# Alternating buffer halves, earlier products on GpSimd, and another route for the down weights and one tile's statistics

## The diff under test

- half(s) numbers all pairs and down sets of a stage in one row, and buffers alternate along it; the waits for rows, stores and first loads follow it.
- In the first stage, raw loads and conversions of gate and up sets happen in tile 1 alone, and all of them are stored there as bf16. Down weights are loaded raw in tile 1 and not stored; in tile 2, GpSimd's queue casts them from HBM to HBM in 32 chunks, one per gate or up set, without subtracting 128. Down sets of tile 2 and of the second stage load these and ScalarE subtracts 128 each time.
- Tile 2's statistics are taken at the start, after tile 1's, from 16 loads into 4 buffers of their own (x1), with ScalarE's squares between its casts; those of the attention stay where they were.
- The attention's rows in tile 2's last down sets get a second pair of buffers (xw), which lie on the attention's weight buffers 2 and 3.
- M * R1 and R1 + 1 move from the start of pool_out into pool_softmax, and the first two rows for the output projection load once the last scores are done.

```diff
--- before.py
+++ after.py
...
+def half(s):
+
+
+    k = SLICE + s.i if s.kind == "d" else s.i - s.sl * SLICE
+    return ((2 * s.ti + s.sl) * (SLICE + NDC // 2) + k) % 2
...
+        F.x1 = [at(f"x1{i}", [128, TF], BF16, 122880 + i * 2048) for i in range(4)]
+        F.xw = [at(f"xw{i}", [128, TF], F32, 40960 + i * 4096) for i in range(2)]
...
     def raw(self, s):
-        return self.p == 0 and (s.ti == 0 or STORE(s))
+        return self.p == 0 and s.ti == 0
     def keeps(self, s):
-        return self.p == 0 and (s.ti == 1) == STORE(s)
+        return self.raw(s) and s.kind != "d"
+
+    def converts(self, s):
+
+        return self.raw(s) or s.kind == "d"
...
         if p == 0:
             for dc in range(NDC):
                 self.pe_stats(e, 0, dc)
+            e.wait_ge(*S.act.at(("mean", p, 0)))
+            e.wait_ge(*S.dve.at(("var", p, 0)))
+            for dc in range(NDC):
+                self.pe_stats(e, 1, dc)
         for s in SETS:
             self.pe_set(e, s)
+    def rows_bf(self, q, dc):
+        return self.F.x1[dc % 4] if q == 1 else self.F.xb[dc % 2]
+
+    def rows_in(self, q, dc):
+        return self.S.x1_in[dc % 4].at(dc) if q == 1 else self.S.xb_in[dc % 2].at((q, dc))
+
...
-            elif self.raw(s):
-                e.wait_ge(*S.act.at(("cv", n, BLOCKS[k - 1])))
+            elif self.converts(s):
+                e.wait_ge(*S.act.at(("cv", p, n, BLOCKS[k - 1])))
...
-            if k == 5 and s.kind == "d" and s.sl == 0 and p == 0:
+            if k == 5 and s.kind == "d" and s.sl == 0 and s.ti == 1 and p == 0:
                 for dc in (2 * s.i, 2 * s.i + 1):
-                    self.pe_stats(e, s.ti + 1, dc)
+                    self.pe_stats(e, 2, dc)
...
             for b in ("11", "12", "22", "21"):
                 self.act_convert(e, 0, b)
             for j in range(NDC // 2):
+                self.act_square(e, 1, 2 * j)
+                self.act_square(e, 1, 2 * j + 1)
                 self.act_cast(e, 0, j, F.xq[j], F.xq[j + 8])
...
-        e.wait_ge(*S.raw_in[i][n % 2].at(n))
-        e.activation(w, w, AF.Identity, bias=c.zero_pt[:]).then_inc(*S.act.up(("cv", n, b)))
+        e.wait_ge(*(S.raw_in[i][n % 2].at(n) if self.raw(SETS[n]) else S.w_in4[i][n % 2].at((p, n))))
+        e.activation(w, w, AF.Identity, bias=c.zero_pt[:]).then_inc(*S.act.up(("cv", p, n, b)))
...
-        ahead = n + 1 if n + 1 < len(SETS) and self.raw(SETS[n + 1]) else None
-        gt = F.gt[s.i % 2]
+        ahead = n + 1 if n + 1 < len(SETS) and self.converts(SETS[n + 1]) else None
+        gt = F.gt[half(s)]
...
+        if s.kind == "d" and s.sl == 0 and s.ti == 1 and p == 0:
+            self.act_square(e, 2, 2 * s.i)
+            self.act_square(e, 2, 2 * s.i + 1)
...
     def act_square(self, e, q, dc):
         S, F, p = self.S, self.F, self.p
-        e.wait_ge(*S.xb_in[dc % 2].at((q, dc)))
-        if dc >= 2:
-            e.wait_ge(*S.pe.at(("st", p, q, dc - 2)))
-        e.activation(F.sq[dc % 2][:], F.xb[dc % 2][:], AF.Square).then_inc(*S.act.up(("sq", p, q, dc)))
+        e.wait_ge(*self.rows_in(q, dc))
+        if dc >= 2 or q == 1:
+            e.wait_ge(*S.pe.at(("st", p, q, dc - 2) if dc >= 2 else ("st", p, 0, NDC - 2 + dc)))
+        e.activation(F.sq[dc % 2][:], self.rows_bf(q, dc)[:], AF.Square).then_inc(*S.act.up(("sq", p, q, dc)))
...
         if b == B12:
-            if s.i >= s.sl * SLICE + 2:
+            k = s.i - s.sl * SLICE
+            if k >= 2:
                 e.wait_ge(*S.dve.at(("hf", p, s.n - 3)))
             elif s.sl or s.ti:
                 for h in range(2):
-                    e.wait_ge(*S.y_out[0][h].at((p, self.last_down(s, 0))))
-                    e.wait_ge(*S.y_out[1][h].at((p, self.last_down(s, 1))))
-        e.activation(F.gt[s.i % 2][b][:], F.ps[:, s.base + b, :], AF.Silu, scale=c.s_sg[:, r:r + 1]).then_inc(
+                    e.wait_ge(*S.y_out[half(s)][h].at((p, self.last_down(s, k))))
+        e.activation(F.gt[half(s)][b][:], F.ps[:, s.base + b, :], AF.Silu, scale=c.s_sg[:, r:r + 1]).then_inc(
...
-            e.wait_ge(*S.xp_in[h].at((2, i)))
-            e.tensor_sub(F.xp[h][:], F.xp[h][:], F.M[:]).then_inc(*S.dve.up(("xc", 0, 2 * i + h)))
+            x = (F.xw if i % 2 else F.xp)[h]
+            e.wait_ge(*(S.xw_in if i % 2 else S.xp_in)[h].at((2, i)))
+            e.tensor_sub(x[:], x[:], F.M[:]).then_inc(*S.dve.up(("xc", 0, 2 * i + h)))
...
+            if self.converts(SETS[n]):
+                e.wait_ge(*S.act.at(("cv", p, n, b)))
...
             self.pool_raw(e, 0)
-            self.pool_raw(e, 1)
-        for s in SETS:
-            if s.n + 2 < len(SETS) and self.raw(SETS[s.n + 2]):
-                self.pool_raw(e, s.n + 2)
-            i = s.n - s.ti * PER_TILE - 2 * SLICE + 1
-            if p == 0 and s.sl == 0 and 0 <= i < NDC // 2:
-                self.pool_rows(e, s.ti + 1, i)
-        if p == 0:
+            for dc in range(NDC):
+                if dc == NDC // 2:
+                    self.pool_raw(e, 1)
+                if dc >= 4:
+                    e.wait_ge(*S.pe.at(("st", p, 1, dc - 4)))
+                    e.wait_ge(*S.act.at(("sq", p, 1, dc - 4)))
+                else:
+                    e.wait_ge(*S.xq_in[NDC - 4 + dc].at(p))
+                e.dma_start(F.x1[dc % 4][:], c.xT[dc * 128:(dc + 1) * 128, TF:2 * TF]).then_inc(*S.x1_in[dc % 4].up(dc))
+            for s in SETS:
+                if s.n + 2 < len(SETS) and self.raw(SETS[s.n + 2]):
+                    self.pool_raw(e, s.n + 2)
+                m = s.n - PER_TILE - s.sl * (PER_TILE // 2) - 1
+                if s.ti == 1 and 0 <= m < NDC:
+                    self.pool_down(e, s.n, s.sl * NDC + m)
+                i = m - 2 * SLICE + 2
+                if s.ti == 1 and s.sl == 0 and 0 <= i < NDC // 2:
+                    self.pool_rows(e, i)
             e.wait_ge(*S.pe.at(("m", p, DOWN[(1, 1, 0)] - 1, 6)))
             for n in range(4):
+                if n == 2:
+                    e.wait_ge(*S.dve.at(("xn", 0, NDC - 1)))
                 self.attn.pool_piece(e, n)
-    def pool_rows(self, e, q, i):
+    def pool_down(self, e, n, m):
+
+        c, S, p = self.c, self.S, self.p
+        r, o = m % NDC, m // NDC * 2 * GW
+        if m >= 4:
+            e.wait_ge(*S.wd_kept[m % 4].at(m - 4))
+        e.wait_ge(*S.pe.at(("m", p, n, 0)))
+        e.dma_start(c.wd_sc[r * 128:(r + 1) * 128, o:o + 2 * GW], c.wd_t[r * 128:(r + 1) * 128, o:o + 2 * GW]).then_inc(
+            *S.wd_kept[m % 4].up(m))
+
+    def pool_rows(self, e, i):
         c, S, F, p = self.c, self.S, self.F, self.p
         for dc in (2 * i, 2 * i + 1):
             if dc >= 2:
-                e.wait_ge(*S.pe.at(("st", p, q, dc - 2)))
-                e.wait_ge(*S.act.at(("sq", p, q, dc - 2)))
+                e.wait_ge(*S.pe.at(("st", p, 2, dc - 2)))
+                e.wait_ge(*S.act.at(("sq", p, 2, dc - 2)))
             else:
-                e.wait_ge(*S.act.at(("rstd", p, 0) if q == 1 else ("xf", p, 1, NDC // 2 - 1)))
-                e.wait_ge(*S.dve.at(("xf", p, q - 1, NDC // 2 - 1)))
-            if q == 1:
-                rows = c.xT[dc * 128:(dc + 1) * 128, TF:2 * TF]
-            else:
-                self.rows_kept(e, 0, dc)
-                rows = c.R1[dc * 128:(dc + 1) * 128, 0:TF]
-            e.dma_start(F.xb[dc % 2][:], rows).then_inc(*S.xb_in[dc % 2].up((q, dc)))
+                e.wait_ge(*S.act.at(("xf", p, 1, NDC // 2 - 1)))
+                e.wait_ge(*S.dve.at(("xf", p, 1, NDC // 2 - 1)))
+            self.rows_kept(e, 0, dc)
+            e.dma_start(F.xb[dc % 2][:], c.R1[dc * 128:(dc + 1) * 128, 0:TF]).then_inc(*S.xb_in[dc % 2].up((2, dc)))
...
-            if n >= PER_TILE or p:
+            if SETS[n].kind == "d":
+                m = SETS[n].sl * NDC + 2 * SETS[n].i + (b[0] == "2")
+                e.wait_ge(*S.wd_kept[m % 4].at(m))
+            else:
                 e.wait_ge(*S.kept[i][n % 2].at(n % PER_TILE))
             e.dma_start(self.block(n, b), self.block_hbm(n, b, True)).then_inc(*S.w_in4[i][n % 2].up((p, n)))
...
             if s.i >= 2:
-                e.wait_ge(*S.y_out[s.i % 2][h].at((p, s.n - 2)))
+                e.wait_ge(*S.y_out[half(s)][h].at((p, s.n - 2)))
             elif h == 0:
-                e.wait_ge(*S.dve.at(("hf", p, DOWN[(s.ti, s.sl, 0)] - 1)))
-                e.wait_ge(*S.act.at(("hf", p, DOWN[(s.ti, s.sl, 0)] - 1, 1)))
+                u = DOWN[(s.ti, s.sl, 0)] - 3 + 2 * s.i
+                e.wait_ge(*S.dve.at(("hf", p, u)))
+                e.wait_ge(*S.act.at(("hf", p, u, 1)))
...
             for h in range(2):
                 dc = 2 * s.i + h
-                if s.i:
-                    e.wait_ge(*S.dve.at(("xn", 0, dc - 2)))
+                if s.i >= 2:
+                    e.wait_ge(*S.dve.at(("xn", 0, dc - 4)))
                 self.rows_kept(e, 0, dc)
-                e.dma_start(F.xp[h][:], self.dst[dc * 128:(dc + 1) * 128, 0:TF]).then_inc(*S.xp_in[h].up((2, s.i)))
```

(91 more changed lines are left out.)

1 line of the change is left out of this document (removed).

## The computation

```python
def _qlinear(x, wq, scale):
    W = (wq.astype(jnp.float32) - 128.0) * scale[:, None]
    return jnp.einsum('bsd,hd->bsh', x, W)
def ffn(x):                       # hidden size 5632, weights are int32 in 0..255
    return _qlinear(silu(_qlinear(x, wq_gate, s_gate)) * _qlinear(x, wq_up, s_up), wq_down, s_down)
def attn(x):                      # 16 heads of 128, RMS norm, rope, causal softmax
    ...
    return out @ wo + bo + x
x = x + 0.5 * ffn(layernorm(x))
x = x + attn(layernorm(x))
x = x + 0.5 * ffn(layernorm(x))
```

## The kernel as it stood

| what | before |
|---|---|
| median of 3 runs (lowest, highest) | 5267.38 us (5252.34, 5885.1) |
| the profiled execution, its slowest core's span | 5261.76 us, 5259.9 us |
| TensorE busy, share of the span | 4762.3 us, 91% |
| VectorE, ScalarE, GpSimd busy | 2836.8 us, 1647.1 us, 678.2 us |
| granted clock, mean of a core | 0.944 to 0.950 |
| GpSimd's transfer queue (q0) | 196.12 MB, 24.7% of the 16 engines' span |
| SyncE's transfer queue (q1) | 316.92 MB, 20.3% |
| ScalarE's transfer queue (q10) | 136.34 MB, 7.5% |
| median from issue to landing | wd_t 15.8 us, wg_t 7.1 us, wd_sc 5.3 us, rows in 7.5 us, rows out 12.9 us |

### Its profile

How to read it: one execution, slowest core, us unless ns; L and a number is a source line. 1 busy time by engine, 2 the same in 40 slices (tenths; PEclk the granted TensorE clock), 3 DMA queues, 4 the chain that set the end, 5 groups by cost and what they waited for, 6 DMA issues and landing times. The chain is left out here.

```text
span 5259.9 us, 70512 instructions; the slowest of 8 cores (5216.0 to 5259.9 us)
## 1 busy us (share of the span) xinstructions
PE 4762.3 (91%) x21332; PEld 2007.9 (38%) x21332; DVE 2836.8 (54%) x3868; ACT 1647.1 (31%) x2030; POOL 678.2 (13%) x755
## 2 busy tenths in 40 slices
PE   2998899799989977998799998888999998999999
PEld 0443344334434433442244432233444443444444
DVE  6664466666536653213581223357665667665665
ACT  2553455334334411113421146623211211220220
POOL 0111111000000001322461201151000000000000
PEclk7999999899989989997699988899999999999999
DMA  3679867965794587545264410063244245236235
GB/s 89 121 124 196 154 115 148 213 149 119 182 190 110 134 209 156 89 78 78 68 182 76 72 29 9 1 196 109 87 158 141 89 163 174 89 100 204 84 93 193
DMA packets 260970, 653.88 MB, mean 124 GB/s; under 512 B 30336, under 2 KB 30464, under 8 KB 260352
## 3 DMA queue, kind: packets, MB, share of 16 engines
q0 software_dynamic: 80000, 196.12, 24.7%
q1 hardware_dynamic: 127616, 316.92, 20.3%
q10 hardware_dynamic: 52992, 136.34, 7.5%
HBM read 675.48 MB, written 161.48 MB: 159 GB/s over the span
## 5 line engine op out<-in xcount | busy, mean ns | idle before, releaser
L383 PE MATMUL ps<-f_xf,f_ws 128*128 128x512 bf16 x7040 | 1567.6, 381 | 103.8 <-ACT f_xf L441 78.9
L383 PEld LDWEIGHTS ps<-f_xf,f_ws 128*128 128x128 bf16 x7040 | 686.0, 98 | 957.3 <-issue 154.7
L657 DVE TENSOR_TENSOR f_ws<-f_wb,f_wb 128x1024 bf16<-128x1024 bf16 (+1 forms) x1200 | 841.2, 737 | 327.1 <-ACT f_wb L449 268.5
L383 PE MATMUL ps<-f_gf,f_ws 128*128 128x512 bf16 x3520 | 819.6, 394 | 124.1 <-DVE ps L679 110.6
L383 PE MATMUL ps<-f_xf,f_wb 128*128 128x512 bf16 x2816 | 652.7, 383 | 38.9 <-ACT f_s L468 38.3
L383 PEld LDWEIGHTS ps<-f_gf,f_ws 128*128 128x128 bf16 x3520 | 353.2, 101 | 584.0 <-issue 203.5
L449 ACT ACTIVATE f_wb<-f_wb,zero_pt 128x1024 bf16<-128x1024 bf16 (+1 forms) x360 | 437.7, 1226 | 78.9 <-ACT f_wb L449 41.8
L983 PE MATMUL ps<-a_X,a_W 128*128 128x512 bf16 x2048 | 448.6, 380 | 11.3 <-PEq L149 11.3
L480 ACT ACTIVATE f_v<-ps 128x512 f32<-128x512 f32 x240 | 143.3, 597 | 993.1 <-PE ps L383 993.1
L687 DVE TENSOR_TENSOR f_v<-f_v,ps 128x512 f32<-128x512 f32 x240 | 164.9, 687 | 490.7 <-ACT f_v L480 490.7
L383 PEld LDWEIGHTS ps<-f_xf,f_wb 128*128 128x128 bf16 x2816 | 274.6, 98 | 388.3 <-issue 72.4
(11 more groups left out here) (166 smaller groups left out, 3467.9 us busy)
## 6 DMA issues: line engine op xcount, KB each, us to landing
f_wb<-wg_sc SPq DMA_DIRECT2D x220, 256.0 KB, 3.9
f_wb<-wu_sc SPq DMA_DIRECT2D x220, 256.0 KB, 3.9
f_wb<-wd_sc SPq DMA_DIRECT2D x160, 352.0 KB, 5.3
f_wb<-wg_t POOLq DMA_DIRECT2D x132, 256.0 KB, 7.1
f_wb<-wu_t POOLq DMA_DIRECT2D x132, 256.0 KB, 7.4
f_wb<-wd_t POOLq DMA_DIRECT2D x96, 352.0 KB, 15.8
R<-f_rows ACTq DMA_DIRECT2D x64, 512.0 KB, 12.9
f_rows<-R SPq DMA_DIRECT2D x64, 512.0 KB, 7.5
```

The lines of the kernel that those rows point to most:

```text
L383: m = e.matmul(F.ps[:, bank, :], w[:, j * 128:(j + 1) * 128], rhs, start=(j == 0 and k < 2), stop=(j == s.nj - 1), skip_group_check=(k > 1))
L657: e.tensor_tensor(self.granule(n, k), self.block(n, x), self.block(n, y), ALU.add if sign > 0 else ALU.subtract).then_inc(*S.dve.up(("sum" ...
```

## On the chip

Run time went down by 2.9%.

The changed kernel is faster: the ratio of its time to the kernel before is 0.9709, 95% interval 0.9666 to 0.9753, which is 153 us of 5260 (130 to 176). The times behind it are 5101.1 and 5113.44 us against 5252.34 to 5267.38 us. The profiled execution of the changed kernel took 5101.1 us, its slowest core's span 5099.6 us.

What follows compares the result with a forecast made beforehand. TensorE was taken to lack work chiefly in the first feed-forward stage's four down runs, where transfers hold up others' queues. Gains of 139 us less 23 gave 116 us; forecast 5150 us, 8 in 10 between 5085 and 5220.

Steps and rivals of the forecast that it cites:

- Statistics at the start: First feed-forward stage: moving tile 2's statistics to the start saves 50 us of waits, matmuls and lower clock; start grows some 8.
- Tile 2's down sets: First stage: without raw loads, conversions' stores and single row buffers, 35 us of VectorE waits, 10 clock, 12 row waits go.
- Tile 1's second down run: First stage: this run keeps its raw loads, yet 12 of its 39.3 us of waits for VectorE go.
- Alternating halves: At stage borders in both feed-forward stages: alternating buffer halves spare waits, 15 us.
- Converted sets at 0.58 us each: Conversions cost 38.3 us over 66 gate and up sets; 40 more down sets, 22 fewer others converted: 10 us lost.
- 22 more stored sets in tile 1: First feed-forward stage: storing 22 more sets costs 5 us.
- Earlier products and loads before the output projection: Around the output projection: issuing products and loads earlier gains 5 us.

## Afterwards

### Why the prediction was right

5150 us was forecast, with 5085 to 5220 around it, and 5101 to 5113 us was measured. The mechanism named was the right one: in the first feed-forward stage the runs of down sets wait for rows that stand behind other transfers. The main cause, outright: the raw loads and stores of weights left tile 2, its two runs of down sets above all, and tile 2's statistics left tile 1's first run of down sets. With the old weight route put back into the changed kernel, 85 of the 153 us were lost again (ratio 0.987 in place of 0.9709); tile 2 grew by 93 us, 60 of them in its down runs and 33 in its gate and up runs. With the statistics alone moved, the kernel before gained 55 us (0.9896). That in tile 2's down runs it is the bytes and not ScalarE's conversions was shown by casts into a scratch tensor that nobody reads: they alone lengthened the two runs by 35 and 33 us, while the changed kernel converts every down set there and runs the first of them in 148.4 us, with 1.4 us of waits.

Term by term:

- Statistics at the start, 50 us less a growth of 8: right, and without the growth. Moved alone they took 48.5 us from tile 1's first down run and left the start with the first gate and up run at 410.8 us (410.7 before), where TensorE had been waiting 71.7 us for normalised rows anyway.
- Tile 2's down sets, 57 us (35 of the waits for VectorE, 10 of clock, 12 of the waits for rows): measured 27.9 + 20.1 = 48 us. The cause was partly mis-named: the single pair of row buffers was counted in. With the buffers put back as before, the last run with its border to attention was 9 us shorter, not longer, and VectorE waited no longer for its rows (7.2 us against 7.5, and 41.8 in the kernel before). The second pair costs some 11 us at that border (16.2 us in place of 5.0), about what the term falls short by.
- Tile 1's second down run, 12 us: measured 14.3, and 14.4 between the changed kernel with the old weight route and without it. A like gain in the first run was overlooked: with the old route, which stores converted down weights there, it took 149.3 us, without it 135.0.
- Alternating halves, 15 us over both stages: nothing. With the old alternation put back no run of gate and up sets grew by more than 0.7 us, and the second feed-forward stage has the same 1652 to 1654 us. In the changed kernel with the old weight route, tile 1's and tile 2's second gate and up runs are 8.4 and 5.9 us shorter than in the kernel before with the statistics moved. The halves may bring that much while stores crowd the borders, which no run tested; with the new route nothing of it is left.
- Converted sets at 0.58 us each, 10 us net against the change (40 more down sets, 22 fewer others): wrong in sign. The 0.58 us were taken from 66 sets of which 44 are stored as well, and much of the price is the store's. In tile 1, where all 44 gate and up sets are converted in both kernels, TensorE's waits for ScalarE's copy between them went from 18.6 to 30.0 us as the stored sets went from 22 to 44. Copies without stores over every second pair of tile 2 cost 1.4 us in one run (271.5 to 272.9 us) and 9.0 us in the other (269.8 to 278.8 us), the stores another 6.2 and 9.4 us. The down sets of the second stage, now all converted and never stored, cost 0.5 us in a run of eight (134.1 to 134.6 us). And the gate and up runs of tile 2 gained 37 us, far more than the 13 us that 22 sets at 0.58 give; 11 of the 37 were not isolated.
- 22 more stored sets in tile 1, 5 us: too little. Between the old weight route and the new one, tile 1's two gate and up runs grew by 12.4 and 14.5 us, 1.2 us for each of the 22 sets.
- Earlier products and loads before the output projection, 5 us: right in size. Tile 1's softmax and projection took 317.0 to 320.4 us over the cores in place of 322.0 to 324.4, and 317.1 to 320.4 us in the kernel with the old weight route, which has the products too; the projection of tile 2 shows no gain outside the spread of the cores.

The sum was 116 us against 153. The term for conversions, 10 us against the change where tile 2's gate and up runs gained 37, outweighs the terms that came to nothing or short. So the path was foreseen in the down runs alone; that errors of both signs partly cancelled in the sum was luck.

### What to carry to other kernels

Where transfer engines are full, ask which transfer the next matmul waits for: take that one out of the stretch, or the bulk that stands in front of it, to a stretch with room; the share itself may stay at 1.00. Price conversions and the stores issued after them in an engine's queue apart, since the stores can be the dearer part (6.2 us against 1.4 in one run here, 9.4 against 9.0 in another). A second buffer brought nothing here once its loads came on time, and it costs if the memory it borrows delays the next stage's first loads.

### What the runs showed of the hardware that was not expected

A run of down sets went at the rate of an undisturbed stretch (617 matmuls in 135.1 us, 4.57 per us, at a granted clock of 1.00) with the transfer engines at a share of 1.00. Two loads of 512 KB that GpSimd issued just ahead of a stage's end went with a border of 16.2 us for TensorE in place of 5.0 us; over the cores and kernels it was 15.6 to 20.1 us with them there and 5.0 to 11.3 us without. And 11.5 MB of casts from HBM to HBM (184.58 to 196.12 MB on GpSimd's queue), whose result nobody reads, cost 68 us when they fell into two runs of down sets with transfer shares of 0.86 and 0.82 without them, while the changed kernel's own 32 casts of the same size each, one in each of 32 gate or up sets, left those runs at 271.5 and 269.8 us, where the second stage without casts has 271.1 and 265.9 us.
